# Another order of TensorE's work within a step of attention: value products in the middle, projection at the end

**Profiler page.** The page is one execution under the profiler, slowest core; times in us unless marked ns, Lnnn a source line. Parts: engine busy times, 40 slices in busy tenths (PEclk is TensorE's granted clock), DMA queues, the critical chain, the costliest instruction groups (busy, mean ns, idle before and its releaser), DMA issues.

```text
span 1191.9 us, 19700 instructions
## 1 busy us (share of the span) xinstructions
PE 1074.9 (90%) x5888; PEld 555.9 (47%) x5888; DVE 876.1 (74%) x1649; ACT 641.0 (54%) x1226; POOL 285.5 (24%) x224
## 2 busy tenths in 40 slices
PE   2789999999999999999799999999989999998793
PEld 2644344533344444555344444555444334553672
DVE  8678886799988787576588778575778997411557
ACT  0212676577765656555465666554556766465131
POOL 7184023100132332010232331010221002103216
PEclk9965899999999999999898999999989999999797
DMA  5363014111400331121310331111201210003205
GB/s 207 97 156 68 28 29 133 63 53 37 130 29 24 117 104 32 39 60 41 103 31 6 110 119 29 52 51 50 66 19 31 72 29 1 19 19 118 78 1 194
DMA packets 58156, 78.83 MB, mean 66 GB/s; under 512 B 20800, under 2 KB 39104, under 8 KB 57024
## 3 DMA queue, kind: packets, MB, share of 16 engines
q1 hardware_dynamic: 57856, 77.11, 21.1%
q10 hardware_dynamic: 192, 0.39, 0.2%
HBM read 44.97 MB, written 27.26 MB: 61 GB/s over the span
## 4 chain that ended last, share of the span: by engine, by line
PE 68%; DVE 17%; ACT 8%; issue 5%; POOL 1%; POOLq 0%; DVEq 0%; DMA 0%; ACTq 0%
PE acc L428 19%; PE scoresT L409 18%; DVE max_half L704 9%; ACT probs L603 7%; PE scores L395 7%; PE aux L442 5%; PE aux L444 4%; PE aux L443 4%; DVE xn L750 2%; PE aux L461 2%; PE aux L452 2%; PE aux L486 1%; PE aux L453 1%; PE aux L454 1%; PE scoresT L442 1%
## 5 line engine op out<-in xcount | busy, mean ns | idle before, releaser
L704 DVE TENSOR_REDUCE max_half<-scores 128x1 f32<-128x512 f32 x1024 | 642.7, 684 | 208.9 <-PE scores L395 207.9
L603 ACT ACTIVATE probs<-scoresT 128x512 f32<-128x512 f32 x1024 | 547.1, 603 | 395.9 <-PE scoresT L409 395.1
L395 PE MATMUL scores<-stack 48*128 48x512 f32 x1024 | 412.5, 483 | 11.7 <-DVE max_half L704 8.1
L409 PE MATMUL scoresT<-stack 51*128 51x512 f32 x1024 | 328.5, 457 | 38.3 <-ACT probs L603 31.2
L428 PE MATMUL acc<-probs,v_now 128*32 128x512 f32 x2048 | 280.2, 619 | 0.8 <-ACT probs L603 0.7
L409 PEld LDWEIGHTS scoresT<-stack 51*128 51x128 f32 x1024 | 130.8, 189 | 221.9 <-ACT probs L603 171.4
L395 PEld LDWEIGHTS scores<-stack 48*128 48x128 f32 x1024 | 171.4, 194 | 88.2 <-DVE max_half L704 69.3
L428 PEld LDWEIGHTS acc<-probs,v_now 128*32 128x32 f32 x2048 | 40.8, 109 | 65.0 <-issue 33.7
L1019 POOL TENSOR_SCALAR f_hi<-whole 128x512 fp32r<-128x512 f32 x36 | 22.3, 621 | 184.8 <-ACT whole L634 130.4
L442 PE MATMUL aux<-f_hi,w_hi 128*128 128x512 f32 x122 | 54.2, 444 | 1.4 <-POOL cell_lo L1036 1.4
L1083 POOL TENSOR_SCALAR cell<-cell_sum 128x1024 f32<-128x1024 f32 x8 | 8.4, 1052 | 190.3 <-DVE cell_sum L795 190.3
(11 more groups left out here) (191 smaller groups left out, 1121.8 us busy)
## 6 DMA issues: line engine op xcount, KB each, us to landing
stack<-halves SPq DMA_DIRECT2D x378, 64.0 KB, 2.7
halves<-parts SPq DMA_DIRECT2D x32, 512.0 KB, 2.8
xn<-in_x SPq DMA_DIRECT2D x4, 1024.0 KB, 5.8
x<-in_x SPq DMA_DIRECT2D x4, 1024.0 KB, 6.9
x_spill<-x SPq DMA_DIRECT2D x3, 1024.0 KB, 3.9
pre_spill<-attn SPq DMA_DIRECT2D x12, 256.0 KB, 2.0
stack<-pre_spill SPq DMA_DIRECT2D x3, 1024.0 KB, 6.9
probs<-x_spill SPq DMA_DIRECT2D x12, 256.0 KB, 6.4
```

The source lines that it names most:

```text
L395: mm(scores[m % BANKS][:, :], q_of(slot, h)[0:STACK, kt * P:(kt + 1) * P], k_of(slot, h)[0:STACK, kh * HALF:(kh + 1) * HALF], start=True, ...
L409: mm(scoresT[m % BANKS][:, :], k_of(slot, h)[0:ROWS, kt * P:(kt + 1) * P], q_of(slot, h)[0:ROWS, qh * HALF:(qh + 1) * HALF], start=True, s ...
L603: run(probs[:, i % 2, h, qh * HALF:(qh + 1) * HALF], scoresT[m % BANKS], ACT.Exp).then_inc(exp_done, 1)
L704: v.tensor_reduce(max_half[:, hp % 2, col:col + 1], scores[m % BANKS][:, :], AX.X, ALU.max).then_inc(scores_used, 1)
```

**Starting point.**

- median of 3 runs: 1192.06 us
- lowest to highest: 1192.05 to 1197.24 us
- the profiled execution, time: 1193.85 us
- the profiled execution, span: 1191.9 us
- TensorE matmuls (PE) busy: 1074.9 us, 90%
- VectorE (DVE) busy: 876.1 us, 74%
- ScalarE (ACT) busy: 641.0 us, 54%
- mean granted clock of TensorE: 0.952
- L704, a row maximum of 128x512 on VectorE: x1024, mean 684 ns
- L603, an exponential of 128x512 on ScalarE: x1024, mean 603 ns
- ScalarE idle ahead of L603, for transposed scores: 395.1 us
- VectorE idle ahead of L704, for scores: 207.9 us

**Task.**

```python
mod = (_silu(L0_c) @ L0_wmod).reshape(L0_c.shape[0], 6, 1, -1)
sa, ca, ga, sb, cb, gb = ...
h = _layernorm(x, axis=-1) * (1 + ca) + sa
# attention
Q, K, V = proj(Wq, bq), proj(Wk, bk), proj(Wv, bv)
probs = softmax(einsum('bhqd,bhkd->bhqk', Q, K) / sqrt(dk), axis=-1)
combined = probs * col_scale                  # 0.5 for the first key, else 1
out = einsum('bhqk,bhkd->bhqd', combined, V)
x = x + ga * (out @ Wo.T + bo)
h = _layernorm(x, axis=-1) * (1 + cb) + sb
# recurrence over the batches t
ft = sigmoid(xt @ wf.T + c @ uf.T + bf)
it = sigmoid(xt @ wi.T + c @ ui.T + bi)
gt = tanh(xt @ wc.T + c @ uc.T + bc)
c = ft * c + it * gt
x = x + gb * tanh(xt @ wo.T + c_final @ uo.T + bo)
```

**Modification.** TensorE's order within a step changes; its instructions, banks and waits stay the same, and so do the programs of the other engines. Before: two tiles of transposed scores, two of scores, one of each, the value products, the fill, one of each. (Without maxima ahead: two transposed, the fill, one, the value products, one.) After: two transposed, two of scores, the value products, two transposed, two of scores, the fill.

```diff
                 for i in range(STEPS):
-                    ahead = maxima_run(ph, i)
-                    for n in range(4):
-                        if n == 3 and (prior or i):
-                            weigh_values(ph, i)
-                        if n == (3 if ahead else 2) and i in ph.at:
-                            fill(ph, *ph.at[i])
+                    for n in (0, 1):
                         exponents(ph, i, n)
-                        if ahead and n == 1:
-                            max_scores(ph, i, 0)
-                            max_scores(ph, i, 1)
-                        elif ahead and n:
+                    if maxima_run(ph, i):
+                        for n in (0, 1):
                             max_scores(ph, i, n)
+                    if prior or i:
+                        weigh_values(ph, i)
+                    for n in (2, 3):
+                        exponents(ph, i, n)
+                    if maxima_run(ph, i):
+                        for n in (2, 3):
+                            max_scores(ph, i, n)
+                    if i in ph.at:
+                        fill(ph, *ph.at[i])
```

**Outcome.** The edit saved 3.7% of the run time.

The changed kernel takes 1148.95 us (median of 4 runs, 1137.38 to 1154.10) against 1192.05 us before (4 runs, 1185.88 to 1197.24): a ratio of 0.963, 95% interval 0.954 to 0.971. It is faster by about 43 us. The two profiled executions have spans of 1152.2 and 1191.9 us, 39.7 us apart, and this difference is what the traces can explain.

A forecast was written before the change was run, and what follows sets the result against it. TensorE was taken to set the pace in steps with a projection. Terms of -50, -2, +19 and -4 us summed to -37 us; with some taken off for VectorE, the forecast was 1160 us, range 1136 to 1196.

The forecast's parts named there:

- a few us taken off for VectorE: Allowance on the -37 us sum: VectorE reads a projection at the step's very end and may begin the next maxima late.
- The main cause: Projection steps: third transposed-scores tile waits 1.18 us for its bank behind the projection; removing this takes 4.32 to 3.91 us.
- What the wait was for: Projection steps: the third transposed-scores tile's bank waits for ScalarE's exponential of the tile that opened the run.
- Saving in steps with a projection or a transpose of features: 122 steps counted as having both a projection and maxima ahead: 0.41 us less each, -50 us.
- The group of two pairs: Two pairs of tiles on TensorE up to the next block: 0.67 us, estimated from three tiles taking 0.66 us.
- Cost in unfilled steps: 58 steps with nothing filling the end: second scores tile waits for its bank, 2.73 to 3.05 us, +19 us.
- Small transposes: Steps with only a small transpose: even to slightly better, VectorE being nearly full, -4 us.
- The last steps, which have no maxima to make ahead: Ten late steps without maxima: about 0.2 us saved each, -2 us.
- The strongest way to the other side: Added break costs what the wait did: filled steps stay 4.37 us, unfilled lose 0.4, near 1220 us; slower 0.16.

**Why the prediction was right.**

The prediction was 1160 us (1136 to 1196), from a sum of -37 us and a few us taken off for VectorE; measured were 1148.95 us against 1192.05, and the traces differ by 39.5 us in the steps. The mechanism was right. That the sum came so close (-37 against -39.5) is in part luck, since its terms missed in both directions: filled steps saved 12 us less than forecast, unfilled ones cost 8.3 us less, and small transposes and late steps saved 6.2 us more.

**The main cause held.** Before, a projection stood directly ahead of the fourth pair of tiles, and the third pair of the next step needed that pair's two banks but got the first only 1.18 us after that pair began, since ScalarE and VectorE could only start on the pair once the projection had passed and the pair was written. TensorE stood still and then started anew: 4.32 us a step. With the projection at the end of the step, TensorE makes two pairs, the value products, two pairs and then the projection, and each bank has come free by the time it is asked for: 3.91 us. The proof is by runs that moved the fills (projections and small transposes) alone. At the step's end, with all else in the order of before, the kernel took 1136.69 us (0.951 of before, interval 0.948 to 0.955). Directly behind the value products, x 1250.90 us in one run. The regrouping into two pairs, value products, two pairs is not the cause.

**What the wait was for, was told by half.** The prediction named ScalarE's exponential (0.60 us) alone. With that exponential halved to 0.38 us, the projection steps stayed at 4.32 us; with VectorE's maximum of the partner tile halved too (0.69 to 0.42 us), they fell to 4.06. In the kernel before, the maximum ends 0.13 us after the exponential (704.34, 704.21) and holds the pair's second tile. No run halved the maximum alone. The sum did not suffer, since the change removes both waits. A change that sped up the exponential alone on the prediction's reading would have brought nothing to these steps.

**Saving in steps with a projection or a transpose of features: -50 forecast over 122, -38.0 measured over 121** (one more lies among the late ones). In an undisturbed step with a projection it is as forecast: 4.32 to 3.91 us by the medians. The group of two pairs was forecast at 0.67 us and took 0.67. The 53 steps whose projection ScalarE reads (queries, keys and gates) fell from 268.8 to 247.2 us, 0.41 each. The shortfall lies in two other places. The forecast counted 36 steps with a transpose of features among the projections; they took only 3.33 us before and saved 11.7 us instead of 14.8. And the 32 steps whose projection VectorE reads fell from 141.6 to 137.0 us, 4.6 instead of 13.1; the forecast feared this when it took some off. Among them the steps with the attention's output projection went from 54.8 to 54.7 us over 12 instead of falling by 4.9. One of them, from the timeline of the changed kernel (start and duration in us, engine, line, operation, tiles, count, and idle time ahead with what ended it):

```profile
347.54 0.69 DVE L838 TENSOR_TENSOR attn<-aux,mod_rows 128x512 f32<-128x512 f32 x1 [0.49 <-PE aux L454]
347.65 0.41 PE L395 MATMUL scores<-stack 48*128 48x512 f32 x2
...
348.55 1.06 DVE L746 TENSOR_SCALAR var_eps<-mean_var 128x4 f32<-128x4 f32 x1
...
349.84 2.47 DVE L706 TENSOR_REDUCE max_half<-scores 128x1 f32<-128x512 f32 x4
...
350.57 0.49 PE L395 MATMUL scores<-stack 48*128 48x512 f32 x1 [0.85 <-DVE max_half L706]
```

VectorE first waits 0.49 us for the projection that now ends the step, reads it, and does the normalisation's small work; so the first maximum starts at 349.84 although its scores were begun at 347.65, and TensorE waits 0.85 us for a bank. The granted clock was 1.00 there. VectorE had been busy for 4.61 of this step's 4.68 us before (351.15 to 355.83) and was busy for 4.80 of its 5.23 us after (347.99 to 353.22): where VectorE is full, a wait taken from TensorE brings nothing.

**Cost in unfilled steps: +19 forecast, +10.7 measured, over 58.** The mechanism is as forecast: in the changed kernel the second tile of scores starts at 294.40, just after the maximum that frees its bank (293.65 + 0.68 = 294.33), and this wait ends last; ahead of it the second tile of transposed scores waits for an exponential of the same run, which the forecast did not name. The size was off for two reasons. An undisturbed step takes 2.94 us, not 3.05, and that is arithmetic: the forecast's own terms, 0.34 + 0.5 + 0.68, make 1.52 and not 1.6, and with 0.4 and 1.0 the step comes to 2.92. The trace has 1.00 us for the value products (291.88 to 292.88), 1.52 to the second tile of scores (292.88 to 294.40) and 0.42 to the next value products (294.82). And 24 of the 58 took over 3.00 us before as well (most of them in the last phase and early in the first), so a step of about 3.0 us is no loss there. In two such steps of the last phase VectorE was busy for 3.05 of 3.05 us and 3.04 of 3.04 (934.87 to 937.92, 940.96 to 944.00), so there its work set the pace; the others were not looked at one by one. Moving the fills alone, which leaves these steps in their old order, took them back to 180.7 us from 193.8.

**Small transposes: -4 forecast, -9.0 measured** (norm -10.8, maxT +1.8; without the four maxT steps that ran at a lower clock in one trace or both, maxT is -0.3). A norm transpose of about 0.6 us is long enough to cover the wait, and its steps gain like filled ones: 3.33 to 2.94 us. The forecast had VectorE too full for that. **The last steps, which have no maxima to make ahead: -2 forecast, -3.2 measured over 17.**

The strongest way to the other side, that the added break costs as much as the wait, did not come about. It priced a single pair at 0.56 us, but in the step that it read this from, the pair's second tile started 0.13 us behind the first (704.26, 704.39) because it waited for the maximum. Without a wait a lone pair takes 0.43 us to the next block (664.27 to 664.70, with the fills alone moved), two pairs 0.67 and three 0.91 (666.28 to 667.19): 0.24 us for each further pair, and so about 0.2 us for a break, by my estimate from these three. The wait that went was thus about 0.6 us, and 0.4 us a step is what is left. The Trainium skill, "TensorEngine Tiling (Array Packing)", section Key Properties, says that changing the tiling mode drains TensorE. The traces agree that there is a break: a lone pair is followed by a block of another shape after 0.43 us (664.27 to 664.70), and inside a run a further pair adds 0.24 us.

**What to carry to other kernels.**

When banks go round, look at what stands between the writing of a bank and the next request for it on the writing engine: long work that needs no such bank belongs there, and not ahead of the tile whose bank is asked for next. Two engines that free two banks for one pair must both be looked at; the chain of waits names one, and shortening that one alone may bring nothing. A regrouping that comes along with such a move should be tried by itself: here moving the fills alone was better (0.951 of before, interval 0.948 to 0.955) than the whole change (0.963, 0.954 to 0.971); the intervals just touch, but the traces place the difference, 13 us of it in the steps without a fill.

**What the runs showed of the hardware.**

Four runs of the changed kernel took 1137.38, 1147.72, 1150.19 and 1154.10 us, with mean granted clocks of TensorE of 0.964, 0.954, 0.947 and 0.946: the order of the times is that of the clocks. Seven runs of the kernel before do not keep that order throughout (1198.20 us at 0.953, 1196.88 at 0.946), so the clock is not all of it. Within the changed kernel's trace an unfilled step took 4.59 us where the granted clock was 0.50, that is 1.2 GHz, and 2.94 us where it was 1.00, 2.4 GHz. Why the clock differs was not looked into.
